# Layer 0 attention: rope by swapped rows, half-row maximum products, and two visits for the probability products

## The chip, the cores and the metric

The kernel runs on one core of one Trainium2 chip. The metric is device time in microseconds (us): the median of 3 runs was 2359.67 us (2358.38 to 2360.65). The profiled execution took 2357.7 us, of which the instructions' own span is 2355.8 us; the 1.9 us between them lie around the span.

## The reference, cut to what matters

The program is a stack of four layers, each an attention or scan block and a feed-forward block with a layer norm behind each. The change touches only the first block:

```
B, L, D = 4, 512, 128;  H, KV, DH = 16, 4, 64
q = (x @ Wq).reshape(B, L, H, DH);  k, v = the same with KV heads
q = q * cos + rotate_half(q) * sin            # rope; k likewise
attn = softmax(einsum('bqkgd,bskd->bkgqs', q, k) * DH**-0.5)
out = einsum('bkgqs,bskd->bqkgd', attn, v).reshape(B, L, H * DH)
x = layernorm(x + out @ Wo)
```

## The kernel before, in words

The function `attention64` holds this block. The 16 heads are taken as 8 pairs; a unit (b, p) is one pair of one of the 4 sequences, so there are 32 units. Two pairs share one key head, so every second unit is *keyed*: it prepares keys too. The work is a software pipeline: while unit u computes its scores, the same unit's code prepares unit u+3 (rope), takes the row maxima of unit u+2, and turns those of u+1.

The stations of one unit, with the lines that the profile names:

- Rope. PE makes q (or k) and a second product with the weights' halves exchanged (`wq_turned`, `wk_turned`; L2000, L2002). DVE multiplies one by cos and the other by sin (L2025). POOL adds the two (L2047, L2050).
- Split. q and k are kept as a high part, rounded to fp32r, and a low part. For q, DVE makes the high part (L2057), POOL the low one (L2067), and ACT copies the high part to `q_max` (L2073). For k, DVE makes both (L2079, L2085).
- Maxima, "m". Eight products of 128 queries by 512 keys (L2008), each followed by a DVE reduction to one column (L2028). PE turns the columns (L2012), DVE copies them out (L2034), SP sends them into a row of `q_max` (L2231).
- Scores, "e". Eight steps s = 0 to 7 (two heads by four key tiles); each is two products into one of two banks (L2100, L2101), and ACT takes the exponential (L2188).
- Probabilities times values, "v". Four visits, one for each key tile, each of two 64-column products side by side (L2112).
- Sum. POOL adds the four key tiles' probabilities in three steps (L2218; below T1, T2, T3), PE multiplies by ones (L2121), ACT copies (L2200), DVE inverts in four pieces (L2152) and multiplies (L2159). One more product, "y", accumulates the output (L2129).

All of it is hand-ordered: each engine runs a list (`pe_unit`, `dve_unit`, `act_unit`, `pool_unit`, `sp_unit`), in order, and waits on counters. The products q, k, m and the turn share three banks in rotation (`pe_use`, `dve_use`): PE may put the next one only when DVE has taken the one three before it. A score step waits for the exponential two steps back, since there are two score banks; the first maximum product of a unit waits for that unit's low part of q; the sum waits for T3.

Of the kernel before, what the change touches and what calls it, by code (L numbers as in the profile page):

```python
# [1844 lines left out]
def attention64(env):  # L1845
# [11 lines left out]
    with Stage(env, "l0a") as st:  # L1857
        yT = st.sb("yT", [P, FULL])
        with Stage(env, "l0a_core") as sc:
            wq, wq_turned = (sc.sb(n, [P, A_HEADS * A_DH]) for n in ("wq", "wq_turned"))  # L1860
            wk, wk_turned = (sc.sb(n, [P, A_KV, P]) for n in ("wk", "wk_turned"))
# [11 lines left out]
            q_t = [sc.sb(f"q_t{i}", [P, SEQ]) for i in range(2)]  # L1873
            k_t = [sc.sb(f"k_t{i}", [P, SEQ]) for i in range(2)]
# [17 lines left out]
            loads = [(wq[:, :], "l0a_wq"), (wq_turned[:, :], "l0a_wq_turned"), (cos[:, :], "l0a_cos"), (sin[:, :], "l0a_sin"),  # L1892
                     (wk[:, :, :], "l0a_wk"), (wk_turned[:, :, :], "l0a_wk_turned"), (wv[:, :], "l0a_wv"), (wo[:, :, :], "l0a_wo")]
# [56 lines left out]
            def keyed(unit):  # L1950
                return unit[1] % PAIRS_PER_KV == 0


            def uses(b, p):
# [15 lines left out]
            before = [(w, (0, p), i) for p in range(3) for w in "qk" if w == "q" or keyed((0, p)) for i in range(2)]  # L1970
# [24 lines left out]
            def pe_use(pe, n, use, since=0):  # L1995
# [828 lines left out]
```

## Time and profile before

| | |
|---|---|
| median of 3 runs | 2359.67 us |
| profiled execution, and its span | 2357.7 us, 2355.8 us |
| this block's steady part (window 82.9 to 581) | 498.1 us |
| busy there: PE, DVE, POOL, ACT | 450.0, 414.0, 327.0, 186.5 us |
| granted TensorE clock there | 0.93 of full speed |

PE, DVE, POOL, ACT and SP are the tensor, vector, GpSimd, scalar and DMA-issuing engines; PEld is PE's weight load. A busy share is an average over the stretch; which engine holds the others up is read from the order of time. A matmul's end is modelled, so the step from one matmul's start to the next one's start tells what it costs. An fp32 product of 512 columns appears as two instructions, a product on fp32r data as one.

### The profile page before, as it was taken

The numbers are of one execution on the slowest core, as the hardware profiler recorded it, in microseconds if no ns is written. First come the engines' busy times: TensorE is split into PE (matmuls) and PEld (weight loads), VectorE is DVE, ScalarE is ACT, GpSimd is POOL, SyncE is SP. The second block draws the span as 40 slices with busy tenths as digits, with TensorE's granted clock in tenths as the row PEclk, the third lists the DMA queues.
The fourth block names the chain that finished last, engine by engine and source line by source line (L and its number), as shares of the span: only waits on it lengthen the run. The fifth ranks groups of instructions, "written<-read, shape, count | busy, mean of one in ns | idle before, by whom it ended". The sixth has DMA issues, their size and how long they took to land. (4 is left out here: it accounts for less than half of the span.)

```text
span 2355.8 us, 30254 instructions
## 1 busy us (share of the span) xinstructions
PE 1857.3 (79%) x9058; PEld 893.1 (38%) x9058; DVE 1773.8 (75%) x3815; ACT 1002.6 (43%) x1963; POOL 866.3 (37%) x707
## 2 busy tenths in 40 slices
PE   4989889889555699659996955998556888829997
PEld 2434334333244233422324422334511333427775
DVE  4788888887555687359974667883368999869998
ACT  1334333333242367126991102663155666425553
POOL 3566666666403022130001021221104666534443
PEclk8999999999777799678997977997686988859998
DMA  2000000000001311051100004110011000020000
GB/s 88 3 5 6 3 5 5 3 5 3 28 1 45 108 43 29 12 173 29 42 22 2 1 29 134 43 43 3 19 28 27 0 0 0 0 91 1 0 0 18
DMA packets 71123, 64.53 MB, mean 27 GB/s; under 512 B 20978, under 2 KB 65524, under 8 KB 70356
## 3 DMA queue, kind: packets, MB, share of 16 engines
q1 hardware_dynamic: 70996, 63.00, 8.8%
q8 instruction: 60, 0.98, 0.2%
q14 instruction: 67, 0.55, 0.1%
HBM read 37.27 MB, written 19.92 MB: 24 GB/s over the span
## 5 line engine op out<-in xcount | busy, mean ns | idle before, releaser
L2188 ACT ACTIVATE l0a_core_probs<-bank 128x512 f32<-128x512 f32 x256 | 152.0, 597 | 325.2 <-PE bank L2101 319.3
L538 PE MATMUL bank<-stg_k_st,stg_q_st 48*128 48x512 bf16 (+3 forms) x768 | 171.8, 348 | 53.5 <-PEq L266 48.5
L1503 POOL TENSOR_TENSOR l3scan_hc<-l3scan_state,l3scan_c_sb 128x512 f32<-128x512 f32 x128 | 162.1, 1269 | 81.9 <-DVE l3scan_state L1485 73.2
L554 PE MATMUL bank<-stg_q_st,stg_k_st 64*128 64x512 bf16 (+3 forms) x768 | 166.2, 335 | 24.8 <-ACT l1a_core_probs L610 7.9
L2028 DVE TENSOR_REDUCE l0a_core_rowmax<-bank 128x1 f32<-128x512 f32 x256 | 168.8, 664 | 18.9 <-PE bank L2008 17.3
L1443 PE MATMUL bank<-l3scan_hc,ident 128*128 128x512 f32 x256 | 152.7, 687 | 30.1 <-DVE l3m_zs L1495 21.0
L591 DVE TENSOR_REDUCE l1f_core_rowmax<-bank 128x1 f32<-128x512 f32 x256 | 154.4, 670 | 10.2 <-PE bank L538 10.1
L2218 POOL TENSOR_TENSOR l0a_core_total<-l0a_core_total,l0a_core_probs 128x1024 f32<-128x1024 f32 x64 | 155.1, 2423 | 8.6 <-ACT l0a_core_probs L2188 1.6
L610 ACT ACTIVATE l1f_core_probs<-bank 128x512 f32<-128x512 f32 x256 | 138.0, 602 | 44.7 <-PE bank L554 41.4
L2008 PE MATMUL bank<-l0a_core_k_hi,l0a_core_q_split 128*128 128x512 f32 x256 | 150.2, 595 | 8.1 <-DVE l0a_core_rowmax L2028 5.1
L1485 DVE TENSOR_TENSOR_SCAN l3scan_state<-l3scan_decay,bank 128x512 f32<-128x512 f32 x128 | 153.9, 1207 | 1.5 <-ACT l3scan_decay L1465 1.5
L1765 POOL TENSOR_TENSOR l3e_hid_lo<-l3e_hid,l3e_hid_hi 128x512 fp32r<-128x512 f32 x72 | 100.9, 1401 | 136.3 <-DVE l3e_hid_hi L1756 136.3
L2112 PE MATMUL bank<-l0a_core_probs,l0a_core_v_st 128*64 128x512 f32 x512 | 137.9, 617 | 0.0
L588 DVE CUSTOM_DVE_ANT_0 bank<-bank,l2a_v_mask 128x512 f32<-128x512 f32 (+3 forms) x256 | 117.0, 517 | 24.4 <-PE bank L538 24.4
L588 DVE CUSTOM_DVE_ANT_0 bank<-bank,l1a_v_mask 128x512 f32<-128x512 f32 (+3 forms) x256 | 116.8, 517 | 21.9 <-PE bank L538 21.9
L1745 ACT ACTIVATE l3e_hid<-bank,l3f_b 128x512 f32<-128x512 f32 x144 | 92.5, 686 | 91.9 <-PE bank L1714 49.8
L2152 DVE RECIPROCAL l0a_core_inv<-l0a_core_inv 128x128 f32<-128x128 f32 x128 | 119.2, 937 | 13.4 <-ACT l0a_core_inv L2200 12.5
L610 ACT ACTIVATE l2a_core_probs<-bank 128x512 f32<-128x512 f32 (+3 forms) x256 | 95.6, 454 | 65.6 <-PE bank L554 65.4
L610 ACT ACTIVATE l1a_core_probs<-bank 128x512 f32<-128x512 f32 (+3 forms) x256 | 95.6, 454 | 63.2 <-PE bank L554 63.1
L554 PEld LDWEIGHTS bank<-stg_q_st,stg_k_st 64*128 64x128 bf16 x768 | 48.6, 93 | 188.5 <-ACT l1f_core_probs L610 53.8
L1759 DVE TENSOR_TENSOR l3e_hid_lo<-l3e_hid,l3e_hid_hi 128x512 fp32r<-128x512 f32 x72 | 117.8, 1636 | 2.5
L1464 ACT COPY l3scan_c_sb<-bank 128x512 f32<-128x512 f32 x128 | 74.9, 585 | 77.6 <-POOL l3scan_hc L1503 55.1
(498 smaller groups left out, 4308.5 us busy)
## 6 DMA issues: line engine op xcount, KB each, us to landing
l3g_w<-in_l3f_w SPq DMA_DIRECT2D x18, 256.0 KB, 5.8
stg_q_st<-l1a_q_scr SPq DMA_DIRECT2D x32, 96.0 KB, 2.5
stg_k_st<-l1a_k_scr SPq DMA_DIRECT2D x32, 96.0 KB, 2.5
stg_q_st<-l1f_q_scr SPq DMA_DIRECT2D x32, 96.0 KB, 2.5
stg_k_st<-l1f_k_scr SPq DMA_DIRECT2D x32, 96.0 KB, 2.5
stg_q_st<-l2a_q_scr SPq DMA_DIRECT2D x32, 96.0 KB, 2.5
stg_k_st<-l2a_k_scr SPq DMA_DIRECT2D x32, 96.0 KB, 2.5
l3m_bc<-l3dt_part SPq DMA_DIRECT2D x48, 64.0 KB, 2.0
```

Of the source, the lines that this page charges most:

```text
L538: nc.tensor.matmul(bank_of["m", n][:, 0:keys_to(qt)], q_st[g][half(r), j, qt * P:(qt + 1) * P], k_st[g][half(r), j, 0:keys_to(qt)], start= ...
L554: nc.tensor.matmul(bank_of["e", n][:, q_from(kt):SEQ], k_st[g][with_max(r), j, kt * P:(kt + 1) * P], q_st[g][with_max(r), j, q_from(kt):SE ...
L588: nc.vector.tensor_tensor_reduce(out=src, in0=src, in1=mask[:, SEQ - keys_to(qt):SEQ], scale=1.0, scalar=-3.0e38, op0=ALU.add, op1=ALU.max ...
L591: nc.vector.tensor_reduce(out, src, AX.X, ALU.max).then_inc(max_done, 1)
L610: nc.scalar.activation(probs[:, kt, h, q_from(kt):SEQ], bank_of["e", n][:, q_from(kt):SEQ], ACT.Exp, scale=scale).then_inc(exp_done, 1)
L1443: nc.tensor.matmul(y_bank[:, :], env.ident[:, :], hc[n % HC_RING][:, :], start=n == 0, stop=n == NS - 1).then_inc(y_done, 1)
L1485: nc.vector.tensor_tensor_scan(state[n % RING][:, :], decay[n % RING][:, :], drive[n % RING][:, :], 0.0, ALU.mult, ALU.add).then_inc(scann ...
L1503: nc.gpsimd.tensor_tensor(hc[n % HC_RING][:, :], state[n % RING][:, :], c_sb[n % RING][:, :], ALU.mult).then_inc(hc_done, 1)
L2008: mm = nc.tensor.matmul(out[:, :], q_split[p % Q_SLOTS][:, h, qt * P:(qt + 1) * P], k_hi[kv][:, :], start=True, stop=True)
L2028: ins = nc.vector.tensor_reduce(rowmax[p % 2][:, s:s + 1], src[:, :], AX.X, ALU.max)
L2188: nc.scalar.activation(probs[p % 2][:, kt, h, :], e_bank[(p + s + (s >= SUM_AT)) % 2][:, :], ACT.Exp, scale=scale).then_inc(exp_done, 1)
L2218: add = nc.gpsimd.tensor_tensor(acc[:, :, :], acc[:, :, :] if kt > 1 else probs[p % 2][:, 0, :, :], probs[p % 2][:, kt, :, :], ALU.add)
```

## The change

Rope's second product goes: DVE multiplies the one product by cos and by a sin whose 32-row blocks are exchanged, SP exchanges the 32-row blocks of the second result by four DMAs inside SBUF (`sp_swap`), and POOL adds when these have landed. The maximum products use the 64 rows of the high part alone, in pairs on the two halves of the array, at steps 0, 2, 4 and 6. The high parts are made by ACT instead of DVE, the low part of k by POOL instead of DVE. The value products are made in two visits of two key tiles: tiles 0 and 1 at step 5, and tiles 2 and 3 at step 2 of the next unit, right before the sum product. POOL's list is in another order, with T3 of the unit before at its head. The weights `wq_turned` and `wk_turned` (512 and 256 KB) are no longer loaded.

```diff
-            loads = [(wq[:, :], "l0a_wq"), (wq_turned[:, :], "l0a_wq_turned"), (cos[:, :], "l0a_cos"), (sin[:, :], "l0a_sin"),
-                     (wk[:, :, :], "l0a_wk"), (wk_turned[:, :, :], "l0a_wk_turned"), (wv[:, :], "l0a_wv"), (wo[:, :, :], "l0a_wo")]
+            loads = [(wq[:, :], dram["l0a_wq"]), (cos[:, :], dram["l0a_cos"]), (wk[:, :, :], dram["l0a_wk"])]
+            loads += [(sin[SWAP * i:SWAP * (i + 1), :], dram["l0a_sin"][SWAP * (i ^ 1):SWAP * (i ^ 1) + SWAP, :]) for i in range(P // SWAP)]
+            loads += [(wv[:, :], dram["l0a_wv"]), (wo[:, :, :], dram["l0a_wo"])]
...
-                return q[0:1] + m[0:1] + q[1:2] + k[0:1] + m[1:2] + k[1:2] + out + m[2:]
+                return q + m[0:2] + k + out + m[2:]
...
-                    mm = nc.tensor.matmul(out[:, :], q_split[p % Q_SLOTS][:, h, qt * P:(qt + 1) * P], k_hi[kv][:, :],
+                    mm = nc.tensor.matmul(out[:, :], q_split[p % Q_SLOTS][half[h], h, qt * P:(qt + 1) * P], k_hi[kv][half[h], :],
...
-                    ins = nc.vector.tensor_tensor((q_t if what == "q" else k_t)[s][:, :], src[:, :], (cos, sin)[s][:, :], ALU.mult)
+                    straight, _, turned = q_t if what == "q" else k_t
+                    nc.vector.tensor_tensor(straight[:, :], src[:, :], cos[:, :], ALU.mult)
+                    ins = nc.vector.tensor_tensor(turned[:, :], src[:, :], sin[:, :], ALU.mult)
...
-                pool.wait_ge(taken, count(use_of(listed, what, 1)) + SHARED)
+                pool.wait_ge(taken, count(use_of(listed, what, 0)) + SHARED)
+                if what == "q":
+                    wait_unit(pool, q_swapped, unit, 64, 64)
+                else:
+                    wait_keys(pool, k_swapped, unit, 64)
...
-                return {("turn", 0): 2, ("q", 0): 0, ("q", 1): 1, ("k", 0): 1, ("k", 1): 2}.get((use[0], use[2]), use[2])
+                return {("turn", 0): 2, ("q", 0): 0, ("k", 0): 1}.get((use[0], use[2]), use[2] // 2 * 2)
...
-                    if s == 1 and is_real(at(b, p, -1)):
-                        pe_v(pe, at(b, p, -1), TPS - 1)
-                    if s == 5 and is_real(at(b, p, -2)):
+                    if s == SUM_AT and is_real(at(b, p, -2)):
                         pe_y(pe, at(b, p, -2))
                     if s == SUM_AT - 1 and is_real(at(b, p, -1)):
+                        pe_v(pe, at(b, p, -1), TPS - 2)
+                        pe_v(pe, at(b, p, -1), TPS - 1)
                         pe_sum(pe, at(b, p, -1))
-                    if s >= 3 and s % 2:
-                        pe_v(pe, (b, p), (s - 3) // 2)
+                    if s == 5:
+                        pe_v(pe, (b, p), 0)
+                        pe_v(pe, (b, p), 1)
...
+                    if s == 3 and is_real(rope):
+                        act_q_high(act, rope)
+                    if s == 4 and is_real(rope) and keyed(rope):
+                        act_k_high(act, rope)
...
             def pool_unit(pool, b, p):
-                u, rope, acc = PAIRS * b + p, at(b, p, 3), total[p % 2]
+                rope = at(b, p, 3)
+                if is_real(at(b, p, -1)):
+                    pool_total(pool, at(b, p, -1), 3)
                 if is_real(rope):
                     for what in "qk" if keyed(rope) else "q":
                         pool_rope(pool, rope, numbered(b, p), what)
+                wait_unit(pool, s_ready, at(b, p, -2), 1, 1)
+                pool_total(pool, (b, p), 1)
+                if is_real(rope):
+                    pool.wait_ge(pool_step, 2 * number((b, p)) + 1)
                     pool_q_low(pool, rope)
                     wait_unit(pool, q_low, rope, 2, 2)
...
+                    if keyed(rope):
+                        pool_k_low(pool, rope)
+                        wait_keys(pool, k_low, rope, 2)
+                pool_total(pool, (b, p), 2)
...
+            def sp_swap(sp, unit, listed, what):
+                b, p = unit
+                sp.wait_ge(taken, count(use_of(listed, what, 0)) + SHARED)
+                _, swapped, turned = q_t if what == "q" else k_t
+                for i in range(P // SWAP):
+                    sp.dma_start(swapped[SWAP * i:SWAP * (i + 1), :], turned[SWAP * (i ^ 1):SWAP * (i ^ 1) + SWAP, :]).then_inc(
+                        q_swapped if what == "q" else k_swapped, 16)
...
             def sp_unit(sp, b, p):
                 turn, rope = at(b, p, 1), at(b, p, 3)
+                if is_real(rope):
+                    for what in "qk" if keyed(rope) else "q":
+                        sp_swap(sp, rope, numbered(b, p), what)
```

POOL before, in a unit that prepares keys and at the head of the next one (q_f and k_f are the roped q and k, q_split takes the low part, total the running sum):

```order
L2047 TENSOR_TENSOR l0a_core_q_f0<-l0a_core_q_t0,l0a_core_q_t1 128x512
L2050 TENSOR_TENSOR l0a_core_k_f<-l0a_core_k_t0,l0a_core_k_t1 128x512
L2067 TENSOR_TENSOR l0a_core_q_split0<-l0a_core_q_f0,l0a_core_q_split0 64x512 x2
L2218 TENSOR_TENSOR l0a_core_total1<-l0a_core_probs1 128x1024
L2218 TENSOR_TENSOR l0a_core_total1<-l0a_core_total1,l0a_core_probs1 128x1024 x2
L2047 TENSOR_TENSOR l0a_core_q_f1<-l0a_core_q_t0,l0a_core_q_t1 128x512
```

The same place on POOL in the changed kernel (k_lo is the low part of k):

```order
L2056 TENSOR_TENSOR l0a_core_q_f0<-l0a_core_q_t0,l0a_core_q_t1 128x512
L2059 TENSOR_TENSOR l0a_core_k_f<-l0a_core_k_t0,l0a_core_k_t1 128x512
L2237 TENSOR_TENSOR l0a_core_total1<-l0a_core_probs1 128x1024
L2076 TENSOR_TENSOR l0a_core_q_split0<-l0a_core_q_f0,l0a_core_q_split0 64x512 x2
L2094 TENSOR_TENSOR l0a_core_k_lo2<-l0a_core_k_f,l0a_core_k_hi2 64x512 x2
L2237 TENSOR_TENSOR l0a_core_total1<-l0a_core_total1,l0a_core_probs1 128x1024 x2
L2056 TENSOR_TENSOR l0a_core_q_f1<-l0a_core_q_t0,l0a_core_q_t1 128x512
```

The first step of the sum has moved ahead of the low part of q, the low part of k has come in behind it, and the last two steps of the sum follow, of which the third now belongs to the head of the next unit's list.

PE before, from step 0 of a unit without keys to its sum product (bank0 and bank1 are the score banks, bank2 to bank4 the shared ones, bank6 takes the value products):

```order
L2100 MATMUL bank0<-l0a_core_q_split2,l0a_core_k_hi1 128x512
L2101 MATMUL bank0<-l0a_core_q_max2,l0a_core_k_lo1 128x512
L2000 MATMUL bank2<-x_feat,l0a_core_wq 128x512
L2008 MATMUL bank3<-l0a_core_k_hi2,l0a_core_q_split0 128x512
L2100 MATMUL bank1<-l0a_core_q_split2,l0a_core_k_hi1 128x512
L2101 MATMUL bank1<-l0a_core_q_max2,l0a_core_k_lo1 128x512
L2112 MATMUL bank6<-l0a_core_probs1,l0a_core_v_st0 64x512 x2
L2000 MATMUL bank4<-x_feat,l0a_core_wq_turned 128x512
L2008 MATMUL bank2<-l0a_core_k_hi2,l0a_core_q_split0 128x512
L2100 MATMUL bank0<-l0a_core_q_split2,l0a_core_k_hi1 128x512
L2101 MATMUL bank0<-l0a_core_q_max2,l0a_core_k_lo1 128x512
L2121 MATMUL bank1<-l0a_core_total1,l0a_core_ones 64x512 x2
```

The same stretch on PE in the changed kernel:

```order
L2109 MATMUL bank0<-l0a_core_q_split2,l0a_core_k_hi1 128x512
L2110 MATMUL bank0<-l0a_core_q_max2,l0a_core_k_lo1 128x512
L2002 MATMUL bank3<-x_feat,l0a_core_wq 128x512
L2010 MATMUL bank4<-l0a_core_k_hi2,l0a_core_q_split0 128x512
L2010 MATMUL bank2<-l0a_core_k_hi2,l0a_core_q_split0 128x512
L2109 MATMUL bank1<-l0a_core_q_split2,l0a_core_k_hi1 128x512
L2110 MATMUL bank1<-l0a_core_q_max2,l0a_core_k_lo1 128x512
L2109 MATMUL bank0<-l0a_core_q_split2,l0a_core_k_hi1 128x512
L2110 MATMUL bank0<-l0a_core_q_max2,l0a_core_k_lo1 128x512
L2121 MATMUL bank6<-l0a_core_probs1,l0a_core_v_st0 64x512 x4
L2130 MATMUL bank1<-l0a_core_total1,l0a_core_ones 64x512 x2
```

The turned product is gone, the two maximum products stand together, and four value products stand directly ahead of the sum product.

## Rows read from the trace of the kernel before

**Rows 1.** Windows: length, engines' busy us, clock, DMA share, GB/s.

```profile
82.90:581.00 498.10, 449.95 (x1477) 194.26 (x1476) 413.99 (x573) 186.50 (x312) 327.03 (x182) 0.93 0.02 4
...
312.50:318.50 6.00, 5.59 (x11) 2.20 (x12) 3.53 (x6) 0.88 (x2) 1.26 (x1) 0.50 0.00 0
```

**Rows 2.** PE timeline, sum products of three units: start, length, instructions.

```profile
316.19 1.98 PE L2121 MATMUL bank<-l0a_core_total,l0a_core_ones 128*64 128x512 f32 x4
...
332.50 1.08 PE L2121 MATMUL bank<-l0a_core_total,l0a_core_ones 128*64 128x512 f32 x4
...
352.30 1.43 PE L2121 MATMUL bank<-l0a_core_total,l0a_core_ones 128*64 128x512 f32 x4
```

**Rows 3.** Timeline of all engines, the stall in a keyed unit.

```profile
307.71 4.43 DVE L2085 TENSOR_TENSOR l0a_core_k_lo<-l0a_core_k_f,l0a_core_k_hi 64x512 fp32r<-64x512 f32 x2
...
312.91 2.07 PE L2000 MATMUL bank<-x_feat,l0a_core_wq_turned 128*128 x2 [3.33 <-DVE l0a_core_rowmax L2028]
```

**Rows 4.** Waits, window 82.9 to 581: who waited for whom, total, times, longest.

```profile
PE bank L2000 <- DVE l0a_core_rowmax L2028: 47.3, 14, 4.0
```

**Rows 5.** PE timeline of a dense stretch.

```profile
304.72 0.39 PE L2101 MATMUL bank<-l0a_core_q_max,l0a_core_k_lo 128*128 128x512 f32 x1
305.03 1.08 PE L2112 MATMUL bank<-l0a_core_probs,l0a_core_v_st 128*64 128x512 f32 x4
306.04 0.50 PE L2008 MATMUL bank<-l0a_core_k_hi,l0a_core_q_split 128*128 128x512 f32 x1
306.38 0.39 PE L2100 MATMUL bank<-l0a_core_q_split,l0a_core_k_hi 128*128 128x512 f32 x1
...
306.85 1.02 PE L2000 MATMUL bank<-x_feat,l0a_core_wq 128*128 x2
...
307.94 0.40 PE L2100 MATMUL bank<-l0a_core_q_split,l0a_core_k_hi 128*128 128x512 f32 x1
```

**Rows 6.** PE timeline in a later block: 64-row and 48-row pairs.

```profile
1151.53 0.39 PE L554 MATMUL bank<-stg_q_st,stg_k_st 64*128 64x512 bf16 x2
1151.76 0.38 PE L538 MATMUL bank<-stg_k_st,stg_q_st 48*128 48x512 bf16 x2
```

**Rows 7.** Groups by line, window 82.9 to 581: count, busy us, mean ns, idle.

```profile
L2028 DVE TENSOR_REDUCE l0a_core_rowmax<-bank 128x1 f32<-128x512 f32 x225 | 148.9, 662 | 14.0 <-PE bank L2008 12.5
L2218 POOL TENSOR_TENSOR l0a_core_total<-l0a_core_total,l0a_core_probs 128x1024 f32<-128x1024 f32 x56 | 136.1, 2431 | 6.3
...
L2067 POOL TENSOR_TENSOR l0a_core_q_split<-l0a_core_q_f,l0a_core_q_split 64x512 fp32r<-64x512 f32 x56 | 71.3, 1273 | 53.9 <-DVE l0a_core_q_split L2057 51.8
...
L2121 PE MATMUL bank<-l0a_core_total,l0a_core_ones 128*64 128x512 f32 x112 | 38.2, 766 | 0.0
...
L2047 POOL TENSOR_TENSOR l0a_core_q_f<-l0a_core_q_t 128x512 f32<-128x512 f32 x28 | 35.7, 1274 | 73.2 <-DVE l0a_core_q_t L2025 73.2
L2073 ACT CAST l0a_core_q_max<-l0a_core_q_split 64x512 fp32r<-64x512 f32 x56 | 34.5, 617 | 1.4
...
L2025 DVE TENSOR_TENSOR l0a_core_q_t<-bank,l0a_core_cos 128x512 f32<-128x512 f32 x27 | 18.7, 691 | 6.1 <-PE bank L2000 5.7
```

**Rows 8.** SP timeline in a later block: DMAs issued one behind another.

```profile
795.42 0.44 SPq L236 DMA_DIRECT2D stg_q_st<-l1a_q_scr  x1
795.90 0.43 SPq L237 DMA_DIRECT2D stg_k_st<-l1a_k_scr  x1
```

**Rows 9.** DMA issues: count, size, median us from issue to landing.

```profile
l3m_bc<-l3dt_part SPq DMA_DIRECT2D x48, 64.0 KB, 2.0
l0a_core_v_st<-l0a_core_v_all SPq DMA_DIRECT2D x16, 128.0 KB, 2.4
```

**Rows 10.** Timeline of all engines ahead of the first scores.

```profile
18.55 4.12 PEld L1912 LDWEIGHTS bank<-l0a_core_wv,x_feat 128*128 128x128 f32 x12 [18.55 <-DMA l0a_core_wo<-in_l0a_wo]
...
29.69 0.69 DVE L2025 TENSOR_TENSOR l0a_core_q_t<-bank,l0a_core_cos 128x512 f32<-128x512 f32 x1 [10.54 <-PE bank L2000]
...
64.74 0.63 PE L2100 MATMUL bank<-l0a_core_q_split,l0a_core_k_hi 128*128 128x512 f32 x1
```

More of the change, by code:

```diff
@@ L1836 @@
 Q_SLOTS = 4
-WITH_KEYS = 13
-WITHOUT_KEYS = 11
-SHARED0 = 2 * 4 + 2 + 2 * A_STEPS + 1
+WITH_KEYS = 11
+WITHOUT_KEYS = 10
+SHARED0 = 3 + 2 + 2 * A_STEPS + 1
+SWAP = 32
 PER_SEQ = PAIRS // 2 * (WITH_KEYS + WITHOUT_KEYS)
@@ L1872, in attention64 @@
             k_lo = [sc.sb(f"k_lo{j}", [P, 2, SEQ], F32R) for j in range(A_KV)]
-            q_t = [sc.sb(f"q_t{i}", [P, SEQ]) for i in range(2)]
-            k_t = [sc.sb(f"k_t{i}", [P, SEQ]) for i in range(2)]
+            q_t = [sc.sb(f"q_t{i}", [P, SEQ]) for i in range(3)]
+            k_t = [sc.sb(f"k_t{i}", [P, SEQ]) for i in range(3)]
             rowmax = [sc.sb(f"rowmax{i}", [P, A_STEPS]) for i in range(2)]
@@ L1957, in uses @@
                 out = [("turn", turn, 0)] if is_real(turn) else []
-                q = [("q", rope, i) for i in range(2)] if is_real(rope) else []
-                k = [("k", rope, i) for i in range(2)] if is_real(rope) and keyed(rope) else []
+                q = [("q", rope, 0)] if is_real(rope) else []
+                k = [("k", rope, 0)] if is_real(rope) and keyed(rope) else []
                 m = [("m", ahead, s) for s in range(A_STEPS)] if is_real(ahead) else []
-                return q[0:1] + m[0:1] + q[1:2] + k[0:1] + m[1:2] + k[1:2] + out + m[2:]
+                return q + m[0:2] + k + out + m[2:]
             def first_use(b, p):
@@ L1968, in first_use @@
                 return n, b
-            before = [(w, (0, p), i) for p in range(3) for w in "qk" if w == "q" or keyed((0, p)) for i in range(2)]
+            before = [(w, (0, p), 0) for p in range(3) for w in "qk" if w == "q" or keyed((0, p))]
             before += [("m", (0, 0), s) for s in range(A_STEPS)] + [("turn", (0, 0), 0)] + [("m", (0, 1), s) for s in range(A_STEPS)]
@@ L2161, in dve_unit @@
             def dve_unit(dve, b, p):
-                last, rope, listed = at(b, p, -1), at(b, p, 3), numbered(b, p)
+                last, listed = at(b, p, -1), numbered(b, p)
                 for s in range(A_STEPS):
@@ L2254, in _ @@
                 def _(sp):
+                    for p in range(3):
+                        listed = [(n, use) for n, use in numbered_before if use[1] == (0, p)]
+                        for what in "qk" if keyed((0, p)) else "q":
+                            sp_swap(sp, (0, p), listed, what)
                     sp_values(sp, (0, 0))
@@ L2289, in _ @@
                     for p in range(3):
+                        act_q_high(act, (0, p))
+                        if keyed((0, p)):
+                            act_k_high(act, (0, p))
                         act_q_copy(act, (0, p))
```

72 lines of the change are left out of this document (33 added, 39 removed).

## The prediction

> **What bounds the kernel now.** First I read the windows, of the block's steady part first [rows 1]: in 498.1 us PE is busy 450.0, DVE 414.0, POOL 327.0, ACT 186.5. PE leads, but it is not alone; the reader should see that no engine is full. The sum product stands once in every unit, four instructions to a visit, 112 in this window [rows 7], so 28 units take 17.8 us each, 35.6 a pair of one keyed unit and one without keys. Then the order of time: from one sum product to the next but one it is 36.1 us (316.2 to 352.3), as 16.3 and 19.8 [rows 2]; the long one is where the pair's stall lies. There DVE spends 4.43 us on the low part of k, PE waits 3.33 us for the reductions queued behind it [rows 3], and this comes 14 times, 47.3 us in all [rows 4]. Behind each such wait the granted clock is 0.50, the lower of its two levels (1.2 and 2.4 GHz), here for all of 312.5 to 318.5 [rows 1]; the sum product there takes 1.98 us instead of 1.08 [rows 2]. So the pair is PE's own work, plus 3.3 us of waiting, plus about 2.5 us of half speed.
>
> PE's own work is read from steps between starts at full clock [rows 5]: a score or maximum product 0.235 us ((306.85 - 306.38) / 2), an fp32 product 0.86 (306.85 to 307.94, less 0.235). A value visit takes 0.31 + 1.01 + 0.34 from 304.72 to 306.38, which without it would be 0.47, so 1.19: 0.86 of streaming, and 0.33 for going into the 64-column layout and back. A pair then holds 32 score and 16 maximum products (11.3), six fp32 rope products (q and turned q twice, k and turned k once: 5.2), two y (1.7), ten visits of values or sums (11.9) and two turns (0.2): 30.3 us. With 3.3 and 2.5 this is 36.1, as measured.
>
> **The change, part by part.**
>
> *Turned products:* three a pair go, -2.6 us of PE. DVE's two multiplications for each stay.
>
> *Visits:* ten become four, six times 0.33: -2.0 us.
>
> *Maximum products:* 16 of 0.235 become 8 pairs. Two 64-row products cost 0.23 together in a later block [rows 6], so -1.9 us of streaming; the new layout on either side may cost 8 x 0.33 = 2.6 at most, by the value visit's price, and nothing at least, since rows 6 follow each other without a gap. I take the upper end, as the value visit is the nearest row; this edit alone then loses 0.7 us a pair.
>
> A rule stands against it: the Trainium skill, "TensorEngine Tiling (Array Packing)", Key Properties, has every change of tiling mode drain the engine. The 0.33 of rows 5 is such a price and agrees; if a pair of half-row products drained nothing, PE would have 2.6 us a pair less, which changes little below, where PE is not what ends last.
>
> PE alone would thus need 30.3 - 2.6 - 2.0 + 0.7 = 26.4 us a pair.
>
> *DVE's casts and low part of k* leave, and the stall of rows 3 goes with its cause. DVE had 414.0 / 28 = 14.8 us a unit [rows 1]; less 4.43 in every second one it keeps 12.6 at most, under PE's 13.2. ACT, with 186.5 / 28 = 6.7 us a unit, hides the two or three casts of some 0.62 [rows 7] that it takes over, unless it waits in its list for POOL (below).
>
> *What is late next is POOL.* A pair there is two times T1, T2, T3 (3 x 2.43), one q sum (1.27) and the q low part (2 x 1.27) [rows 7], and once a k sum (1.27) and now the low part of k, bounded by the q low part's 2 x 1.27: 26.0 us; with a handover of 0.1 at each of 14 steps (the 56 sums waited 6.3 us in all [rows 7]) 27.5. That alone is near PE's 26.4. But POOL's list is in order, and in a keyed unit it now waits for the exchanged k. Counted from a keyed unit's first score product:
>
> 1. q's product ends at 1.3 (0.47 + 0.86); DVE then does two multiplications, two reductions, the normalization (a 0.69-like product) and k's two multiplications, 2 x 0.69 + 2 x 0.66 + 0.69 + 2 x 0.69 = 4.8: k is ready for SP at about 6.5.
> 2. SP issues four DMAs 0.48 apart [rows 8], the last 1.4 after the first. It lands 2.0 (64 KB from memory) to 2.4 us later (128 KB inside SBUF) [rows 9]: 9.9 to 10.3. I take 10.1.
> 3. POOL then runs without a gap: k sum 1.3, T1 2.4, q low 2.55, k low 2.55, T2 2.4, T3 2.4, six handovers: 14.2, to 24.3.
> 4. T3 releases the sum product of the next unit: 0.9. Behind it PE has a turn, steps 3 to 7, y, three maximum pairs and one double value visit: 5 x 0.47 + 0.86 + 3 x 0.56 + 2.05 + 0.1 = 7.1.
>
> Sum 32.3 us for the pair; in the same list ACT's copy to `q_max` (2 x 0.62) waits for the q low part ahead of its last exponential and comes out at the same 32.3. So PE gets about 6 us of waiting a pair, in three pieces of 1.3 to 2.8 us. Whether the clock falls is not shown for such pieces: between nothing and the 2.5 us of today. Part of a fall lies in the wait for T3 itself; I take 1.2. Pair: 33.5, against 35.6: 14 x 2.1 = -29 us.
>
> *Ahead of the first scores:* the block starts its multiplications at 29.69 and its first scores at 64.74, 35.0 us [rows 10]. The same kind of walk with the new lists: unit 0's q lands at 1.4 + 3.4 = 4.8, its q sum ends at 6.1, its k sum at 8.0, its low parts at 13.3 (1.27 each, with ACT's casts between), unit 1's q sum at 14.6, and unit 2's four multiplications, which need that, at 17.4; then 16 reductions of 0.66, with the turn and SP's maxima beside the second half: 28. That is -7 us; the swaps cost 3.4 each time, and DVE no longer spends 3.3 on the low part of k. The 768 KB of weights less, of some 4.6 MB that have to land by 18.55 [rows 10], give 0 to -3.1; I take -2.5. The last three units without rope save some 1 us each in visits: -3.
>
> Sum: 2357.7 - 29 - 7 - 2.5 - 3 = 2316 for the profiled execution, whose time is 2.0 below the median of 2359.67; so 2318.
>
> **The rivals.**
>
> *B. The clock falls behind every wait for T3 as it does today.* For: three pieces of waiting in 10 us. Against: the stall of today is one piece of 3.3. Pair 34.8 to 35.2, gain 8 us instead of 29: 2339.
>
> *C. PE sets the pace.* If the k exchange is early and POOL's waits overlap, the pair is POOL's bare 27.5: 14 x 8.1 = 113 us less, 2234. Against: POOL's list puts 14.2 us behind the landing and the sum product behind that, and no other order is possible in it.
>
> *D. The exchange is slow, and the kernel slower.* Place: `sp_swap` of k in a keyed unit. If the four pieces land one after another, at 2.0 us each, k lands at 6.5 + 8.0 = 14.5, and the pair is 36.7, with 1.2 for the clock 37.9: 14 x 2.3 = +32; ahead of the first scores three units lose 4.6 each, +14 - 7. With -2.5 and -3 the time is 2393. It decides from a landing 2.4 us later than in step 2 (41.5 us of gain over 14 pairs and three units). For: no row shows four pieces of 32 partitions. Against: rows 8 and 9, where DMAs issued 0.48 apart are not held to 2 us each. The Trainium skill, "DMA: Bandwidth & Descriptors", Rules for kernel authors, says that transfers to disjoint partition halves serialize and advises one transfer over all partitions; taken for the whole landing time, that is this case.
>
> *E. The change only moves the bound:* gains and waits cancel to within 0.2% (about what a measurement of this kernel can tell from no change).
>
> **How the numbers follow.** A 0.58, B 0.19, C 0.08, D 0.10, E 0.05. A's own range is 2290 to 2338: the pair at 32.3 gives 14 x 1.2 = 17 less, 2301, and the cheap end of the half-row layouts some 10 more; the other end is B. The range that leaves out no more than C and D is 2285 to 2350. Faster is A, B and C, 0.85; the same 0.05; slower 0.10.
>
> **What would show it.** Right: no low part of k on DVE; in the windows the block's pairs at 32 to 35 us; PE's wait ahead of the sum product, put down to POOL's sum, 1 to 3 us once a pair; POOL without gaps from the k sum to T3; the swaps' landing 3.4 us behind the second multiplication; value visits four products long. Wrong: PE without waits (C); POOL waiting for the swap more than 4 us behind DVE (D); a granted clock in the steady part below 0.85 (B); or a chain of waits through an engine not walked here.

## The result, and the profile after

The changed kernel's median is 2327.12 us (2321.65 to 2337.6, four runs) beside 2360.16 us for the kernel before on the same chip: a ratio of 0.9868, interval 0.9853 to 0.9884, 33 us less. The forecast was 2318, so the direction and the mechanism came out, 9 us short. The execution that was profiled took 2337.6 us and is the longest of the four; a second profile of the same kernel comes from its repetition among the experiments (median 2324.99, profiled span 2322.5).

Where the 33 us lie is read from windows that are cut at the same work as [rows 1]: from the first sum product to the 29th, 14 pairs. The columns are length, busy us (and instructions) of PE, PEld, DVE, ACT and POOL, granted clock, DMA share, GB/s. The first fence is the changed kernel's first profile: the steady part, everything behind the changed block, the stretch from the first multiplication to the first score product, and one pair with what follows it.

```profile
76.80:544.60 467.80, 407.78 (x1396) 162.23 (x1393) 307.79 (x472) 223.16 (x381) 357.61 (x210) 0.94 0.11 27
...
598.90:2335.90 1737.00, 1333.41 (x7292) 670.09 (x7304) 1283.78 (x3094) 783.19 (x1596) 482.53 (x479) 0.83 0.11 33
28.10:56.40 28.30, 13.63 (x26) 5.43 (x24) 15.16 (x26) 8.01 (x13) 16.99 (x14) 0.61 0.23 56
...
366.40:398.70 32.30, 27.62 (x100) 11.16 (x100) 22.14 (x34) 15.80 (x27) 25.57 (x16) 1.00 0.12 29
...
398.70:405.00 6.30, 6.23 (x19) 2.61 (x19) 3.00 (x5) 3.01 (x5) 2.98 (x2) 0.73 0.00 1
```

Its second profile, the steady part and everything behind the block:

```profile
78.40:539.30 460.90, 402.69 (x1397) 160.94 (x1394) 307.83 (x472) 223.24 (x381) 357.89 (x210) 0.95 0.12 28
...
593.60:2322.50 1728.90, 1325.07 (x7306) 662.45 (x7304) 1283.87 (x3094) 783.51 (x1596) 482.45 (x478) 0.84 0.11 33
```

And the part behind the block in the kernel before, whose code is the same:

```profile
635.40:2355.80 1720.40, 1317.36 (x7306) 656.92 (x7304) 1284.18 (x3094) 783.22 (x1596) 481.94 (x478) 0.85 0.11 33
```

A pair now takes 467.8 / 14 = 33.4 us, in the second profile 460.9 / 14 = 32.9, against 35.6; the same kernel's steady part thus differs by 6.9 us between two executions. DVE's 414 us have become 308; POOL's 327 have become 358. The whole block ends at 598.9 and 593.6 instead of 635.4: 36.5 and 41.8 us earlier. The rest of the program gives back 16.6 and 8.5: it has the same instructions, but PE is busy 1333 or 1325 us there instead of 1317, at a clock of 0.83 or 0.84 instead of 0.85.

The waits of the steady part are in the main those of the forecast; POOL's wait for exponentials ahead of T1 was not in its walk (who waited for whom, total us, times, longest):

```profile
POOL l0a_core_total L2237 <- ACT l0a_core_probs L2192: 38.2, 17, 3.8
...
PE bank L2130 <- POOL l0a_core_total L2237: 28.0, 14, 2.8
...
POOL l0a_core_q_f L2056 <- DMA l0a_core_q_t<-l0a_core_q_t: 23.1, 12, 2.8
POOL l0a_core_k_f L2059 <- DMA l0a_core_k_t<-l0a_core_k_t: 22.8, 12, 3.1
PE bank L2109 <- ACT l0a_core_probs L2192: 18.4, 15, 1.4
...
PE bank L2010 <- POOL l0a_core_q_split L2076: 9.1, 12, 1.9
```

The 47.3 us of [rows 4] are gone. In their place PE waits 28.0 for the sum, 18.4 for exponentials and 9.1 for the low part of q, and POOL waits for the exchanged blocks. One pair in order of time (start, length, instruction, idle before it and its releaser):

```profile
366.46 1.08 PE L2130 MATMUL bank<-l0a_core_total,l0a_core_ones 128*64 128x512 f32 x4 [1.13 <-POOL l0a_core_total L2237]
...
373.39 0.40 PE L2110 MATMUL bank<-l0a_core_q_max,l0a_core_k_lo 128*128 128x512 f32 x1
...
373.71 0.50 PE L2010 MATMUL bank<-l0a_core_k_hi,l0a_core_q_split 64*128 64x512 f32 x2
...
374.49 0.40 PE L2110 MATMUL bank<-l0a_core_q_max,l0a_core_k_lo 128*128 128x512 f32 x1
...
374.73 0.40 PE L2109 MATMUL bank<-l0a_core_q_split,l0a_core_k_hi 128*128 128x512 f32 x1
...
379.85 0.68 DVE L2029 TENSOR_TENSOR l0a_core_k_t<-bank,l0a_core_sin 128x512 f32<-128x512 f32 x1
...
380.56 2.41 SPq L2258 DMA_DIRECT2D l0a_core_k_t<-l0a_core_k_t  x4
...
384.42 1.28 POOL L2059 TENSOR_TENSOR l0a_core_k_f<-l0a_core_k_t 128x512 f32<-128x512 f32 x1 [1.66 <-DMA l0a_core_k_t<-l0a_core_k_t]
...
385.66 2.37 POOL L2237 TENSOR_TENSOR l0a_core_total<-l0a_core_probs 128x1024 f32<-128x1024 f32 x1
...
388.33 2.61 POOL L2076 TENSOR_TENSOR l0a_core_q_split<-l0a_core_q_f,l0a_core_q_split 64x512 fp32r<-64x512 f32 x2 [0.30 <-POOL l0a_core_total L2237]
...
391.02 2.62 POOL L2094 TENSOR_TENSOR l0a_core_k_lo<-l0a_core_k_f,l0a_core_k_hi 64x512 fp32r<-64x512 f32 x2
...
392.91 0.50 PE L2109 MATMUL bank<-l0a_core_q_split,l0a_core_k_hi 128*128 128x512 f32 x1 [1.24 <-ACT l0a_core_probs L2192]
...
393.87 4.77 POOL L2237 TENSOR_TENSOR l0a_core_total<-l0a_core_total,l0a_core_probs 128x1024 f32<-128x1024 f32 x2 [0.22 <-POOL l0a_core_k_lo L2094]
...
398.77 1.52 PE L2130 MATMUL bank<-l0a_core_total,l0a_core_ones 128*64 128x512 f32 x4 [2.75 <-POOL l0a_core_total L2237]
```

The forecast's walk can be laid over it. The keyed unit's first score product is at 374.73, 8.3 us behind the sum (forecast 8.0). k is ready for SP at 380.53, 5.8 us later (6.5). POOL starts the k sum at 384.42, 9.7 us in (10.1). It then runs to 398.64 with no gap above 0.3: 14.2 us (14.2). The next sum product is at 398.77: 32.3 us from sum to sum, as walked, all of it at clock 1.00. Behind the last wait the clock is 0.73 from 398.7 to 405 and the sum product takes 1.52 instead of 1.08.

That fall does not come in every pair. Counted as here, between the sum products that wait, each profile has 13 whole pairs. Behind a wait of 0.2 to 1.4 us the pair takes 32.3 to 32.5 us, in all 13 cases of the two profiles. Behind a wait of 2.6 to 2.9 us ten of 13 take 33.7 to 35.5, at a mean clock of 0.86 to 0.95 (one at 0.99), and the other three 32.4 to 32.5. The first profile has seven of the long pairs, the second three. The pair ahead of the one above is a long one:

```profile
331.04:366.46 35.42, 32.29 (x101) 12.48 (x101) 22.13 (x34) 16.35 (x28) 25.54 (x16) 0.86 0.11 26
```

So the mean lies 0.6 to 1.1 us above the clean 32.3, where the forecast had put 1.2 for the clock, and the mix of the two lengths goes with the 6.9 us between the profiles. Why some waits of this length are followed by a lower clock and others not stays open; without the exchange (below) a wait of 2.6 to 2.9 us stands in every pair, and ten of 13 pairs run at 1.00.

### The profile page after: what moved, and what is told of

Its sections match the earlier page's. It is cut to its first block and busy times, and to the rows that moved or that the text cites. A ratio compares the mean times of both kernels' runs of the same rounds, so it can differ in the third digit from the quotient of the medians.

```text
span 2335.9 us, 30293 instructions
## 1 busy us (share of the span) xinstructions
PE 1823.6 (78%) x8948; PEld 871.4 (37%) x8962; DVE 1657.4 (71%) x3703; ACT 1045.8 (45%) x2043; POOL 900.9 (39%) x739
## 5 line engine op out<-in xcount | busy, mean ns | idle before, releaser
L2192 ACT ACTIVATE l0a_core_probs<-bank 128x512 f32<-128x512 f32 x256 | 147.0, 597 | 115.6 <-PE bank L2110 114.1
L2033 DVE TENSOR_REDUCE l0a_core_rowmax<-bank 128x1 f32<-128x512 f32 x256 | 163.9, 683 | 46.0 <-PE bank L2010 43.5
L554 PE MATMUL bank<-stg_q_st,stg_k_st 64*128 64x512 bf16 (+3 forms) x768 | 166.7, 336 | 26.6 <-ACT l1a_core_probs L610 7.6
L2109 PE MATMUL bank<-l0a_core_q_split,l0a_core_k_hi 128*128 128x512 f32 x256 | 141.4, 552 | 23.0 <-ACT l0a_core_probs L2192 22.1
L2121 PE MATMUL bank<-l0a_core_probs,l0a_core_v_st 128*64 128x512 f32 x512 | 132.5, 641 | 0.0
```

What stands on the lines that cost most here:

```text
L554: nc.tensor.matmul(bank_of["e", n][:, q_from(kt):SEQ], k_st[g][with_max(r), j, kt * P:(kt + 1) * P], q_st[g][with_max(r), j, q_from(kt):SE ...
L2033: ins = nc.vector.tensor_reduce(rowmax[p % 2][:, col:col + 1], src[:, :], AX.X, ALU.max)
L2109: nc.tensor.matmul(out[:, :], k_hi[kv][:, keys], q_split[slot][:, h, :], start=True, stop=False)
L2192: nc.scalar.activation(probs[p % 2][:, kt, h, :], e_bank[(p + s + (s >= SUM_AT)) % 2][:, :], ACT.Exp, scale=scale).then_inc(exp_done, 1)
```

## The experiments

Theory A is the forecast's: the pair is a chain through k's exchange, POOL's list, the sum product and PE's tail. Its rivals are P (PE's own work sets the pair), H (half rows save PE time, so full rows cost), and S (all that is gained is DVE's stall, the visits are free). V and W came up later. Medians are beside 2327.12 for the changed kernel; ratios are against the kernel before, run on the same chip in the same set (its medians there were 2359.11 to 2361.09). The edits are shown shortened: `last` is the unit before, and tests that a unit exists are left out.

**Maximum products over all 128 rows again.**

```diff
-q_split[p % Q_SLOTS][half[h], h, qt * P:(qt + 1) * P], k_hi[kv][half[h], :],
+q_split[p % Q_SLOTS][:, h, qt * P:(qt + 1) * P], k_hi[kv][:, :],
```

> The changed kernel with the maximum products in full 128 rows again (order, visits, swaps as changed). Theory A (a pair of units is set by a chain: the exchanged k lands, POOL runs its list without a gap to T3, the sum product, then the rest of the unit on PE): only the three half-row pairs behind the sum product count; each costs 0.63 us in the changed trace against 0.47 in full rows, so 3 x 0.16 = 0.5 us a pair, 7 us less than the changed kernel's 2327. Theory P (a pair is set by PE's own work): all eight pairs count, 1.3 us a pair, 18 us less. Theory H (half rows are the cheaper form): 10 to 25 us more.

Measured: 2312.99 us (2308.52 to 2316.67), ratio 0.9792 (0.9772 to 0.9812), 14 less. H falls: half rows cost time. A had said 7 and P 18, and 14 does not tell them apart. The steady part does, if roughly: it is 459.2 us, 8.6 or 1.7 less than in the two profiles of the changed kernel, while PE is busy 18 or 12 less. The price stands in the pair above: from the low score product at 373.39 to the one at 374.49 with one half-row pair between them 1.10 us, without one 0.47 [rows 5]; so 0.63 for two products that take 0.47 in full rows and that the forecast had at 0.56.

```profile
75.60:534.80 459.20, 390.22 (x1398) 181.26 (x1394) 309.20 (x472) 222.58 (x381) 357.89 (x210) 0.95 0.12 28
```

**The low part of k behind T3, in the next unit's list.**

```diff
 pool_total(pool, at(b, p, -1), 3)
+late = at(b, p, 2)
+if keyed(late): pool_k_low(pool, late)
...
 pool_q_low(pool, rope)
-if keyed(rope): pool_k_low(pool, rope)
 pool_total(pool, (b, p), 2)
```

> The changed kernel with the low part of k moved in POOL's list: not between the low part of q and T2 of the keyed unit, but behind T3 at the head of the next unit. Theory A: T3 and the sum product come up to 2.6 us earlier in every pair, as far as PE is waiting there (1.1 to 2.8 us in the changed trace): 15 to 36 us less than 2327, most likely 25. Theory P: nothing, within 5 us.

Measured: 2289.45 us (2283.63 to 2292.75), ratio 0.9703 (0.9683 to 0.9724), 38 less. The same work on the same engine, 2.6 us out of the chain: 14 pairs of 30.6 us instead of 33.4 (32.9). PE's waits for the sum, of this kernel:

```profile
PE bank L2130 <- POOL l0a_core_total L2239: 0.5, 3, 0.2
```

28.0 us of waiting have become 0.5. This is the run that tells A from P: no instruction of PE has changed. A's range ended at 36; the 2 beyond it are within the scatter of the medians (beside 2324.99, the changed kernel's other median, the gain is 36).

**The low part of k on DVE again, otherwise the changed kernel.**

```diff
-nc.gpsimd.tensor_tensor(k_lo[kv][half[h], h, :], k_f[half[h], :], k_hi[kv][half[h], :], ALU.subtract)
+nc.vector.tensor_tensor(k_lo[kv][half[h], h, :], k_f[half[h], :], k_hi[kv][half[h], :], ALU.subtract)
...
+if s == 6 and keyed(rope): dve_k_low(dve, rope)
```

> The changed kernel with the low part of k on DVE again, at step 6 of the keyed unit; casts stay on ACT, POOL's order stays but for that entry. Theory A: T3 is up to 2.6 us earlier, and DVE's 4 us lie beside PE's wait for the low part of q: 10 us less than 2327 (25 less to 10 more). Theory S (the change's gain is that DVE no longer stalls PE): the stall of 3.3 us and its half speed come back, 30 to 70 us more.

Measured: 2309.52 us (2306.91 to 2310.65), ratio 0.9775 (0.9758 to 0.9791), 18 less. S falls: DVE's 2 x 1.74 us do no harm in the new order, and PE waits 3.0 us for the sum in all:

```profile
PE bank L2130 <- POOL l0a_core_total L2236: 3.0, 4, 0.9
```

Its first scores come 14.8 us later than in the changed kernel (71.1 against 56.4); in the steady part alone it gains 31 or 24 us (436.8 against 467.8 and 460.9). So the low part of k on DVE does not by itself make the stall of [rows 3]. What else of the old order it needed is not shown: the turned products alone (below) do not bring it back either, as PE waits there for the sum, 31.7 us, and not for DVE; no run puts the casts back on DVE.

**No exchange.** The four DMAs and POOL's wait for them are left out; POOL adds the unexchanged product.

```diff
-wait_unit(pool, q_swapped, unit, 64, 64)
...
-nc.gpsimd.tensor_tensor(q_f[p % 2][:, :], q_t[0][:, :], q_t[1][:, :], ALU.add)
+nc.gpsimd.tensor_tensor(q_f[p % 2][:, :], q_t[0][:, :], q_t[2][:, :], ALU.add)
...
-sp_swap(sp, rope, numbered(b, p), what)
```

> The changed kernel without the exchange: POOL adds the sine products as they stand, so rope's result is not the reference's; no swap DMAs are issued and none is waited for. Theory A: POOL's k sum starts some 3.9 us earlier in every keyed unit, until PE or POOL's own 27.5 us a pair takes over: 45 to 60 us less than 2327. Theory P: only the part ahead of the first scores is shorter, 5 to 10 us less.

Measured: 2292.16 us (2278.51 to 2297.77), ratio 0.9718 (0.9696 to 0.974), 35 less; A expected 45 to 60 and P 5 to 10, and both missed. What stops it from giving more stands in its waits:

```profile
POOL l0a_core_total L2233 <- ACT l0a_core_probs L2188: 54.6, 29, 3.8
PE bank L2126 <- POOL l0a_core_total L2233: 39.2, 14, 2.9
```

With the exchange gone, POOL comes early to T1 and waits there for the exponentials, 54.6 us instead of 38.2; behind T1 stand the low parts, T2 and T3 as before, and PE still waits for the sum. A took the landing for the only thing that POOL's run waits for; T1's exponential is a second one, and the pair comes down to 31.0 us only.

**The two rope products again, everything else as changed.** `wq_turned` and `wk_turned` are loaded, PE makes the second product, no DMAs.

```diff
-q = [("q", rope, 0)]
+q = [("q", rope, i) for i in range(2)]
...
-nc.tensor.matmul(out[:, :], wq[:, p * P:(p + 1) * P],
+nc.tensor.matmul(out[:, :], (wq, wq_turned)[s][:, p * P:(p + 1) * P],
...
-sp_swap(sp, rope, numbered(b, p), what)
```

> The changed kernel with rope by two products again (turned weights loaded, no swaps), everything else as changed: half-row maxima, two visits, casts on ACT, low part of k on POOL, POOL's new order. Theory A: k is ready for POOL some 2.5 us earlier than by the exchange, and PE's 2.6 us a pair more lie in its waits: 20 to 35 us less than 2327, with 3 us back for the loads. Theory P: 2.6 us a pair more, 36 us above 2327.

Measured: 2308.41 us (2306.65 to 2310.65), ratio 0.9779 (0.976 to 0.9797), 19 less; A's range began at 20, P expected 36 more. Here three fp32 products a pair are back on PE, and the pair is still shorter than with the exchange (454.6 / 14 = 32.5):

```profile
74.90:529.50 454.60, 422.20 (x1478) 176.19 (x1476) 310.11 (x472) 223.03 (x381) 355.96 (x209) 0.97 0.02 5
```

PE is busy 422.2 us, 14 more than in the changed kernel, and that in a shorter stretch. But two things changed here at once, the exchange that went and the products that came. The kernel without either is the one above, with a steady part of 433.6 us:

```profile
70.10:503.70 433.60, 387.03 (x1396) 155.25 (x1392) 307.59 (x472) 223.00 (x381) 357.04 (x210) 0.98 0.02 5
```

Against it the products add 35 us of busy PE and 21 us of time (16 in the medians). So PE's waits take in some of the added work, not all of it; the exchange costs more than that.

**k's product directly behind q's.**

```diff
-return q + m[0:2] + k + out + m[2:]
+return q + k + m[0:2] + out + m[2:]
...
-("k", 0): 1
+("k", 0): 0
```

> The changed kernel with k's product and its two multiplications directly behind q's, ahead of the first two maxima. SP is still busy with q's four DMAs until some 5.4 us into the unit, so k's exchange lands about 1 us earlier. Theory A: 1.0 us a pair, 14 us less than 2327. Theory P: within 5 us.

Measured: 2315.91 us (2312.01 to 2319.36), ratio 0.981 (0.9791 to 0.9828), 11 less. A's 14 is near and P's "at most 5" is not, but A's mechanism is not borne out. In a pair at full clock the k sum starts 9.36 us behind the first score product (297.26 to 306.62) instead of 9.69, 0.3 earlier and not 1.0, as SP issues k's four DMAs behind q's:

```profile
300.11 2.47 SPq L2258 DMA_DIRECT2D l0a_core_q_t<-l0a_core_q_t  x4
302.69 2.43 SPq L2258 DMA_DIRECT2D l0a_core_k_t<-l0a_core_k_t  x4
...
306.62 1.28 POOL L2059 TENSOR_TENSOR l0a_core_k_f<-l0a_core_k_t 128x512 f32<-128x512 f32 x1 [1.27 <-DMA l0a_core_k_t<-l0a_core_k_t]
```

That pair takes 32.0 us against 32.3, 4 us over 14 pairs. Where the rest of the 11 comes from is not shown.

**Four value visits again, and the sum in a visit of its own.**

```diff
-if s == SUM_AT - 1: pe_v(last, TPS - 2); pe_v(last, TPS - 1); pe_sum(last)
-if s == 5: pe_v((b, p), 0); pe_v((b, p), 1)
+if s == 1: pe_v(last, TPS - 1)
+if s == SUM_AT - 1: pe_sum(last)
+if s >= 3 and s % 2: pe_v((b, p), (s - 3) // 2)
```

> The changed kernel with the value products in four visits at steps 1, 3, 5 and 7 again, and the sum product in a visit of its own; all else as changed. Theory A: behind the sum product three single visits of 1.19 us stand in place of one double visit of 2.05: 1.5 us a pair, 21 us more than the changed kernel's 2327. Theory P: six visits of 0.33 us more a pair, 28 us more. If visits cost nothing where they stand (theory S, the gain is the stall's alone): within 5 us.

Measured: 2368.95 us (2365.14 to 2376.48, ten runs), ratio 1.0038 (1.0025 to 1.0052): 42 more than the changed kernel, and slower than before. A said 21, P 28, S at most 5; all are too small. PE at the end of a pair, and the windows of the steady part and of what follows that sum:

```profile
311.77 0.40 PE L2110 MATMUL bank<-l0a_core_q_max,l0a_core_k_lo 128*128 128x512 f32 x1
315.68 1.97 PE L2130 MATMUL bank<-l0a_core_total,l0a_core_ones 128*64 128x512 f32 x4 [3.52 <-POOL l0a_core_total L2236]
317.59 0.38 PE L2014 MATMUL bank<-ident,l0a_core_rowmax 128*8 128x128 f32 x1
```

```profile
77.00:585.90 508.90, 440.69 (x1397) 153.80 (x1396) 309.81 (x474) 225.96 (x381) 357.34 (x210) 0.91 0.11 26
315.60:321.40 5.80, 5.72 (x11) 1.83 (x11) 2.43 (x4) 2.06 (x4) 2.03 (x2) 0.50 0.00 1
```

The wait ahead of this sum is 3.5 us instead of 2.75, and the clock is 0.50 behind it, as behind the stall of before [rows 1, 2]. Two theories were set up for the 42. V: it is the price of six visits a pair, 0.5 us each. W: the merged visit is worth much of it because two key tiles stand ahead of the sum, where they fill the wait for T3 and hold the clock.

**Tiles 0 and 1 apart, tiles 2 and 3 still with the sum.**

```diff
-if s == 5: pe_v((b, p), 0); pe_v((b, p), 1)
+if s >= 3 and s % 2 and s < 7: pe_v((b, p), (s - 3) // 2)
```

> The changed kernel with key tiles 0 and 1 taken in a visit each (at steps 3 and 5), tiles 2 and 3 still together ahead of the sum product: two more visits a pair. Of the 42 us that four visits a unit cost, theory V (each of the six visits costs the same, 0.5 us) expects a third of them here, +14 us against the changed kernel. Theory W (what the merged visit is worth is above all that it stands ahead of the sum and fills the wait for T3, which is kept here) expects no more than the price of the switches, 14 x 2 x 0.33: 0 to +9 us.

**Only tile 3 with the sum, tiles 0 to 2 apart.**

```diff
-if s == SUM_AT - 1: pe_v(last, TPS - 2); pe_v(last, TPS - 1); pe_sum(last)
+if s == SUM_AT - 1: pe_v(last, TPS - 1); pe_sum(last)
...
+if s >= 3 and s % 2: pe_v((b, p), (s - 3) // 2)
```

> Four value visits a unit, tiles 0, 1 and 2 at steps 3, 5 and 7, but tile 3 directly ahead of the sum product and so in one visit with it: against the run with four visits and a separate sum visit two visits a pair fewer, and one visit (0.86 us) ahead of the sum. Theory V expects two sixths of its 42 us gone: +28 against the changed kernel. Theory W: part of the wait for T3 is filled again and the clock falls in fewer units; +10 to +25 against the changed kernel, with a wait ahead of the sum between the 28.0 us (changed kernel) and the 43.1 us (four visits).

**Four visits, and the output product moved ahead of the sum** (the edit against the kernel with four visits).

```diff
-if s == SUM_AT: pe_y(pe, at(b, p, -2))
+if s == SUM_AT - 1: pe_y(pe, at(b, p, -2))
```

> The run with four value visits and a separate sum visit, but with the output product y (0.86 us) moved from behind the sum product to directly ahead of it; the visits are as they were. Theory V (the visits' price alone) expects no change against that run, +42 us against the changed kernel. Theory W (the wait for T3, empty, and the half speed behind it) expects that y fills 0.86 us of the wait and leaves the tail behind it: 12 to 35 us less, +7 to +30 against the changed kernel.

**The changed kernel again, unaltered.**

> The changed kernel once more, unaltered. All theories: the same median, 2322 to 2337 us. It asks whether the 16 us that the blocks behind the changed one took longer in its profiled execution (1737.0 us against 1720.4) belong to the kernel or to that execution: if to the execution, the profile here has 1718 to 1728 us there, and the block itself again 468 us from the first sum to the 29th.

Measured, in one set: the changed kernel 2324.99 us (2321.09 to 2331.01; ratio 0.9856, 0.9829 to 0.9882); tiles 0 and 1 apart 2338.88 (0.9921, 0.9895 to 0.9948), +14; only tile 3 with the sum 2368.02 (1.0032, 1.0016 to 1.0048), +43; output product ahead of the sum 2343.5 (0.9932, 0.9907 to 0.9957), +19, which is 25 less than four visits without it. For the changed kernel, 1718 to 1728 us behind the block and 468 in the steady part had been expected; the profile has 1728.9 and 460.9.

V has the first right and the other two wrong: y's move leaves every visit as it was and takes off 25 us where V said nothing. W has the third right, 25 in its 12 to 35, and the second not at all; of the first it said at most 9, and 14 is not clearly apart from that, as the two ratios' intervals leave some 5 to 25. PE ahead of the sum and the windows, first with tile 3 alone there, then with y there:

```profile
312.19 1.08 PE L2121 MATMUL bank<-l0a_core_probs,l0a_core_v_st 128*64 128x512 f32 x4
316.96 1.98 PE L2130 MATMUL bank<-l0a_core_total,l0a_core_ones 128*64 128x512 f32 x4 [3.69 <-POOL l0a_core_total L2235]
```

```profile
301.63 1.09 PE L2130 MATMUL bank<-l0a_core_total,l0a_core_ones 128*64 128x512 f32 x4 [2.66 <-POOL l0a_core_total L2236]
```

```profile
77.20:559.50 482.30, 429.23 (x1399) 150.72 (x1398) 309.79 (x474) 225.68 (x382) 357.60 (x210) 0.95 0.11 27
301.60:306.30 4.70, 4.67 (x13) 1.37 (x13) 2.43 (x4) 1.90 (x4) 1.81 (x2) 0.64 0.00 1
```

With y ahead the wait is 2.66, the sum itself still runs at full speed, and the mean clock of the steady part is 0.95 instead of 0.91. With tile 3 alone the wait is 3.69, no shorter than with four visits, and 46.8 us in all against 43.1, where W said at most 43.1: W's number forgot that tile 3 stood ahead of the sum in that kernel too, one score step earlier. Only tile 2, moved over from the end of the unit before, and y add work between the last T3 and this one. So the six visits divide like this: two a pair behind the sum, 14 us; tile 2's place ahead of the wait and the visit it saves, 29 (2368 - 2339); and the sum's joining the last value visit nothing (2368.02 against 2368.95), since it falls into the wait. How the 25 of y's move divides can be read: its steady part is 26.6 us shorter than with four visits (482.3 against 508.9), PE's wait for the sum 14.5 less, and PE's busy time 11.5 less (429.2 against 440.7) for the same instructions at a higher clock. For the 29 it is read only roughly: the wait is 15.9 more with tile 2 moved (46.8 against 30.9), the switch is at most 28 x 0.33 = 9 by [rows 5], and the rest is left to the clock. PE's wait for the sum with four visits, with y ahead, with tiles 0 and 1 apart, and with tile 3 alone there:

```profile
PE bank L2130 <- POOL l0a_core_total L2236: 43.1, 14, 3.5
```

```profile
PE bank L2130 <- POOL l0a_core_total L2236: 28.6, 14, 2.7
```

```profile
PE bank L2130 <- POOL l0a_core_total L2236: 30.9, 14, 2.8
```

```profile
PE bank L2130 <- POOL l0a_core_total L2235: 46.8, 14, 3.7
```

**Full-row maxima, the low part of k behind T3, and k's product first, together.**

> The changed kernel with three edits at once: maxima in full rows, the low part of k behind T3, k's product directly behind q's. Theory A: 0.5 + 1.8 + 1.0 us a pair, less what PE's own work no longer hides: 30 to 45 us less than 2327. Theory P: 18 us less, from the full rows alone.

Measured: 2266.01 us (2260.03 to 2269.18), ratio 0.9586 (0.9563 to 0.9608): 61 below the changed kernel and 95 below the kernel before on its chip. The sum 14 + 38 + 11 = 63 is nearly reached. A expected 30 to 45 and missed: the parts add up better than that.

```profile
75.00:486.50 411.50, 379.67 (x1396) 174.80 (x1398) 307.52 (x472) 220.97 (x381) 358.90 (x210) 0.98 0.13 31
```

A pair is 29.4 us, PE is busy 92% of it at a clock of 0.98. PE no longer waits more than 0.2 us for a sum in the steady part; its largest wait there is for exponentials, 18.9 us in all.

## Why the prediction was right, and where it missed

- **The stall goes, POOL's list is next, PE does not set the pace** (forecast A): right. [Rows 3] have no counterpart, and moving 2.6 us out of POOL's run moves the mean pair by 2.3 to 2.8. Rival C (2234) would have needed PE without waits; it still waits 28.0 us for the sum alone.
- **The pair, 33.5 us**: 33.4 and 32.9. Its four steps came out at 5.8, 9.7, 14.2 and 8.3 where 6.5, 10.1, 14.2 and 8.0 were walked. Two sizes inside are off and cancel in part: k is ready 0.7 earlier, and SP issues the four pieces 0.6 us apart (2.41 for four), not the 0.48 of [rows 8].
- **The exchange, rival D**: a piece lands 2.0 us after its issue, and the k sum starts 3.9 us behind the trigger, where the four one after another would have needed 8. The Trainium skill, "DMA: Bandwidth & Descriptors", Rules for kernel authors, says that transfers to disjoint partition halves serialize; these four 32-partition pieces do not show it in their landing. The exchange is a loss all the same, but a smaller one: the kernel with the turned products is 19 us faster. The pieces' count, size and median landing:

```profile
l0a_core_k_t<-l0a_core_k_t SPq DMA_DIRECT2D x55, 64.0 KB, 2.0
```

- **The clock, 1.2 us a pair**: 0.6 to 1.1 by the two profiles, near, but by luck: it was a value between nothing and today's 2.5, and the pairs themselves split into some that pay nothing and some that pay 1.4 to 3.2. Rival B took the fall for every pair and is too dear. The reading of the kernel before was too simple already: over the 5 us from the end of each of its 14 stalls, the clock is 0.50 in six and 0.66 to 0.71 in the other eight, not 0.50 behind each. One of the eight:

```profile
349.30:354.30 5.00, 5.00 (x13) 2.10 (x13) 3.44 (x7) 1.12 (x2) 1.26 (x1) 0.66 0.00 0
```

- **Half-row maxima**: sign right, size small. The term took 0.56 for a pair; it is 0.63, and with full rows the kernel is 14 us faster. The Trainium skill, "TensorEngine Tiling (Array Packing)", Key Properties, says that changing the tiling mode drains the engine; the trace agrees: what the shorter rows save in streaming, 0.24 by the bf16 pairs of [rows 6], is less than what the changes of layout would then cost, 0.40.
- **PE's own work, 26.4 us a pair**: the clean pair has PE busy for 27.6 at clock 1.00. The half rows explain 0.6 of the 1.2; the rest I can't assign.
- **The visits, 2.0 us a pair**: the largest term mis-sized. It was priced as PE's own time, six times 0.33, 28 us over 14 pairs. Taking the merging back costs 42, as the tile that now stands ahead of the sum also fills the wait for T3 and the clock stays higher (0.94 instead of 0.91).
- **Ahead of the first scores, -7**: from 35.0 to 28.3 us, -6.7 (forecast 28). What follows, from the first score product to the first sum product, had been put at nothing without a reason; it takes 20.4 and 21.0 us instead of 18.1, 2.3 to 2.9 more.
- **The loads, -2.5**: -1.6 and -0.6 (first multiplication at 28.1 and 29.1, after 29.69).
- **The units without rope, -3**: nothing; 32.7 us from the 29th to the last sum in both kernels. PE's busy time there fell by only 1.1 us, and that went into waits for exponentials.
- **The rest of the program, 0**: the step that failed for the total. The block ends 36.5 and 41.8 us earlier (forecast 41.5; that the second agrees is luck, as 8 us more than forecast in its steady part, 37.2 for 29, stand against the shortfalls of the items above), but the unaltered blocks behind it took 16.6 and 8.5 us more. Over the profiles of the eleven other kernels of the experiments, with the same code there, that part is 1718.7 to 1728.2 us; so the 1737.0 belongs to that execution, while the 1728.9 is just past their upper end, and the 1720.4 of the kernel before is near the lower one. Why its granted clock differs from one execution to the next stays open.

## What to carry to other kernels

When a stall is removed, walk the in-order list that ends last in the new order, and ask of each entry whether it has to stand ahead of the release: the same 2.6 us of POOL work, once a pair, cost 38 us less behind the release than ahead of it. Work that has to be done anyway is well placed in an engine's wait: with the output product moved ahead of the sum, four visits cost 25 us less. Work that is added is not free because the engine waits: the second rope products, 35 us of busy PE, cost 16 to 21. A change made of several edits can gain as a whole while most of its parts lose: here the exchange, the half rows and the low part of k ahead of T2 cost 19, 14 and 38 us, each taken back alone, and of the parts taken back only the merged visits gained, 42. The casts on ACT were not taken back alone.

## What the runs showed of the hardware

- The same subtraction into the low part of k takes 1.27 us on POOL, 2.2 on DVE in the kernel before [rows 3] and 1.74 on DVE in the changed order. The group of the changed kernel, then that of the kernel with it on DVE again (busy us, mean ns, idle):

```profile
L2094 POOL TENSOR_TENSOR l0a_core_k_lo<-l0a_core_k_f,l0a_core_k_hi 64x512 fp32r<-64x512 f32 x28 | 35.6, 1271 | 2.1
```

```profile
L2094 DVE TENSOR_TENSOR l0a_core_k_lo<-l0a_core_k_f,l0a_core_k_hi 64x512 fp32r<-64x512 f32 x28 | 48.6, 1737 | 0.4
```

- Half-row products in pairs, alternated with full-array ones, cost more than full rows (0.63 against 0.47 us for two), although a bf16 pair of 64 rows is followed by the next pair after 0.23 [rows 6].
- DMAs inside SBUF of 32 partitions are issued 0.6 us apart and land in 2.0; four together take 3.9 us from trigger to use.
- Code that nobody touched took between 1718.7 and 1737.0 us in fourteen profiles of thirteen kernels, at granted clocks from 0.83 to 0.85 in the three shown above.
